# First feed-forward layer of a macaron block: who splits the weights of the routed experts, and when

## The chip, the core and the metric

The kernel runs on one core of a Trainium2 chip. The metric is the device time of one execution in microseconds; the kernel before takes 506.77 us (median of 3 runs, 506.55 to 506.98). The engines are TensorE (PE in the profile, with its weight loads as PEld), VectorE (DVE), ScalarE (ACT), GpSimd (POOL) and SyncE (SP), which here only issues transfers.

## What is computed

A block in macaron form: half a feed-forward layer, an attention layer with gated slots, and half a feed-forward layer again, on 2048 tokens of width 128. The same feed-forward weights serve both times.

```python
x = x + 0.5 * ffn(layernorm(x))
x = x + attention(layernorm(x))
x = x + 0.5 * ffn(layernorm(x))

def ffn(x):                      # 1 shared expert, 8 routed ones, inner width 256
    shared = (silu(x @ shared_gate.T) * (x @ shared_up.T)) @ shared_down.T
    probs = sigmoid(x @ router_w.T + routing_bias)
    scores, indices = top_k(probs, 2)          # w: the normed scores, 0 for experts not chosen
    g = silu(einsum('th,ehi->tei', x, gate_w))
    u = einsum('th,ehi->tei', x, up_w)
    return shared + einsum('tei,eih,te->th', g * u, down_w, w)
```

## The kernel before

All nine experts (E = 9, number 0 is the shared one) are computed densely for all tokens. To keep float32 accuracy with float16 matmuls, each factor is held as two float16 parts, a high one and the rest: `xt_hi`, `xt_lo` for the tokens, `w_hi[:, e]`, `w_lo[:, e]` for the 768 columns of expert e's weights, `h_hi`, `h_lo` for the hidden values. Each product is three matmuls (hi by hi, lo weights by hi, hi weights by lo).

The weights arrive as float32 in a ring `wf` of three slots (WF = 3; expert e in slot e % 3), loaded by transfers that SP issues. They are split once, in the first layer (f = 0). Expert 0 is split by ACT (`w_hi = 64 w`, line 282) and DVE (`w_lo = 64 w - w_hi`, line 693) in `split_first`. Experts 1 to 8 are split by POOL, each in three instructions on 128x768: scale (line 559, into `wsc`), cast to `w_hi` (561), subtract into `w_lo` (563). POOL starts on them as soon as the four inverse deviations of the layer norm are done. A slot of the ring is free again when `wscaled` says that POOL has scaled out of it. Behind the experts POOL splits the weights of the attention layer and clears some tiles.

The layer runs over experts, over four groups g of 512 tokens, and over two halves ih of the inner width. I count these halves u = 8e + 2g + ih. For one half:

- PE computes gate and up into two banks (`unit`, lines 1143 to 1145, six matmuls of 512 columns), and between two units one half of an earlier group's down projection (`down_half`, line 1131, 12 matmuls of 128 columns). `unit` u waits for `h` of u - 2 (semaphore `hmul_done`), `down_half` for `h_lo` of both halves of its group (`hlo_done`).
- ACT applies silu to the gate (`gate_s`, 313), and once DVE has formed the product, rounds it to `h_hi` (318).
- DVE adds an earlier down projection to `x` (`add_half`, 796, two instructions), forms `h` (807), and then `h_lo` of the half before (813).

Each engine runs its instructions in the order in which the code stands. For expert 0 the routing is sewn into DVE's work (max, indices, sums, `pick`, weights `wts`, lines 748 to 788; the semaphore `route_step` counts its eight steps). In the first layer, experts 1 to 7 are a hardware loop (`Fori`) on each engine and expert 8 is written out; the second layer has the same code without any weights to split, and its routed experts are all in the loop. PE waits before expert e of the first layer for `wlo_done` of that expert.

Of the kernel before, what the change touches and what calls it, by code (L numbers as in the profile page):

```python
# [15 lines left out]
ALU = mybir.AluOpType  # L16
ACT = mybir.ActivationFunctionType
# [8 lines left out]
D = 128  # L26
# [5 lines left out]
E = ER + 1  # L32
# [16 lines left out]
WF = 3  # L49
BY_DVE = (1, 1, 2)  # L50
# [37 lines left out]
def macaron_kernel(nc, x_in, consts, w_ffn, w_router, router_bias, w_qkvg, w_low, w_slots, w_out, gnorm, out):  # L88
# [3 lines left out]
    with ExitStack() as ctx:  # L92
# [131 lines left out]
        wscaled, whi_done, wlo_done, wr_split = sem("wscaled"), sem("whi_done"), sem("wlo_done"), sem("wr_split")  # L224
        var_done, shift_done = sem("var_done"), sem("shift_done")
# [21 lines left out]
        def _(sp):  # L247
# [6 lines left out]
            for e in range(1, E):  # L254
                if e == WF:
                    sp.wait_ge(wlo0_done, 1)
                elif e > WF:
                    sp.wait_ge(wscaled, e - WF)
# [15 lines left out]
        def _(act):  # L274
            act.dma_start(wf[:, 0, :], w_ffn[0]).then_inc(experts_loaded[0], 16)

            def split_first():
# [4 lines left out]
                act.activation(w_hi[:, 0, :], wf[:, 0, :], ACT.Copy, scale=WS).then_inc(whi0_done, 1)  # L282

# [41 lines left out]
            def ffn(f):  # L325
                for g in range(NG):
                    step(f, 0, g, True)

                with act.Fori(1, E - 1 if f == 0 else E) as e:
                    for g in range(NG):  # L330
                        step(f, e, g, False)
                if f == 0:
# [200 lines left out]
        def _(pool):  # L533
# [21 lines left out]
            for e in range(1, E):  # L555
                pool.wait_ge(experts_loaded[e], 16)
                if e > 1:
                    pool.wait_ge(wlo_done, e - 1)
                nc.gpsimd.tensor_scalar(wsc[:, :], wf[:, e % WF, :], WS, None, ALU.mult).then_inc(wscaled, 1)
                pool.wait_ge(wscaled, e)  # L560
                nc.gpsimd.tensor_copy(w_hi[:, e, :], wsc[:, :]).then_inc(whi_done, 1)
                pool.wait_ge(whi_done, e)
# [9 lines left out]
            def split(hi, lo, src, scaled, n):  # L572
# [10 lines left out]
                  wsc[:, 0:6 * LOW].rearrange("p (b r) -> p b r", b=3), E - 1)  # L583
            split(wqkvg_hi[:, :], wqkvg_lo[:, :], wqkvg[:, :], wsc[:, 0:4 * D], E)

            def stack_slots():

                rows = slice(0, SLOT_ROWS)
                pool.wait_ge(wlo_done, E + 1)
                nc.gpsimd.tensor_scalar(wsc[rows, 0:2 * HM], wslots[rows, :], WS, None, ALU.mult).then_inc(wscaled, 1)  # L590
                pool.wait_ge(wscaled, E + 2)
                nc.gpsimd.tensor_copy(wslots_hi[rows, :], wsc[rows, 0:2 * HM]).then_inc(whi_done, 1)
                pool.wait_ge(whi_done, E + 2)
# [3 lines left out]
                pool.wait_ge(wscaled, E + 3)  # L597
# [6 lines left out]
            pool.wait_ge(wlo_done, E + 2)  # L604
# [80 lines left out]
        def _(dve):  # L685
            nc.vector.memset(wts[:, :, 0:1], 0.5 / (WS * HS)).then_inc(shared_set, 1)

            def split_first():
# [4 lines left out]
                nc.vector.scalar_tensor_tensor(w_lo[:, 0, :], wf[:, 0, :], WS, w_hi[:, 0, :], ALU.mult, ALU.subtract).then_inc(wlo0_done, 1)  # L693

# [134 lines left out]
            def ffn(f):  # L829
                step(f, 0, 0, None, (route_best, None))  # L830
                step(f, 0, 1, None, (route_which, route_sum))
                step(f, 0, 2, None, (route_inverse, route_share))
                step(f, 0, 3, None, (route_pick, route_weigh))
                route_weights(f)
                routed(f, 8)
                with dve.Fori(1, E - 1 if f == 0 else E) as e:
                    for g in range(NG):
                        step(f, e, g, e - 1)
                if f == 0:

# [242 lines left out]
        def _(pe):  # L1083
# [63 lines left out]
            def ffn(f):  # L1147
# [10 lines left out]
                with pe.Fori(1, E - 1 if f == 0 else E) as e:  # L1158
# [304 lines left out]
```

## Time and profile before

| | |
|---|---|
| median of 3 runs | 506.77 us |
| profiled execution | 506.91 us, of which 504.9 us span |
| busy, share of the span | PE 88%, DVE 86%, ACT 63%, POOL 33% |
| the same, last chain of work | PE 55%, DVE 20%, ACT 10%, no cause shown ("issue") 8% |
| mean granted TensorE clock | 0.97 of full speed |

The span is what the engines took between the first and the last instruction; about 2 us of the execution lie outside. A row of the profile gives start or stretch, busy time and, in square brackets, how long the engine stood idle before the instruction and what released it.

### The profile page before, as it was taken

The page shows a single profiled execution, that of the slowest core. Times are in us where ns is not written, and L with a number is a line of the kernel's source. Part 1 is how long each engine was busy: PE and PEld are TensorE (multiplying, and loading weights), DVE is VectorE, ACT ScalarE, POOL GpSimd, SP SyncE. Part 2 cuts the span into 40 slices and gives each one's busy share as a digit, 9 for nine tenths or more (in the row PEclk, how much of TensorE's full clock was granted, in tenths as well). Part 3 has the DMA queues.
Part 4 walks back from the last instruction along what each step waited for, and adds up shares of the span by engine and source line. Part 5 has one row for each costly group of instructions (what it writes and reads, how often), then busy time and mean ns, then how long its engine had stood idle before and what let it go on. Part 6 is the DMA issues. An engine that isn't in the chain of part 4 may idle for free.

```text
span 504.9 us, 12339 instructions
## 1 busy us (share of the span) xinstructions
PE 446.7 (88%) x3879; PEld 313.0 (62%) x3895; DVE 433.5 (86%) x1139; ACT 316.5 (63%) x683; POOL 166.0 (33%) x199
## 2 busy tenths in 40 slices
PE   0787899999999775999999999975899999999996
PEld 0444566666666463788888888764456666666664
DVE  3699999999999963799999999975899999999996
ACT  3544455555555476889898989845555555555553
POOL 2999990000000236466666666633000000000000
PEclk9999999999999987799999999995999999999999
DMA  6222000000000000000000000000000000000002
GB/s 214 87 70 81 1 1 0 0 0 0 0 0 1 1 2 0 2 0 1 1 1 0 0 0 0 0 1 1 1 1 2 0 0 0 0 0 0 0 0 83
DMA packets 6697, 6.98 MB, mean 14 GB/s; under 512 B 818, under 2 KB 5170, under 8 KB 6676
## 3 DMA queue, kind: packets, MB, share of 16 engines
q1 hardware_dynamic: 6532, 6.33, 4.2%
q10 hardware_dynamic: 144, 0.39, 0.2%
q8 instruction: 11, 0.18, 0.2%
q14 instruction: 10, 0.08, 0.1%
HBM read 5.67 MB, written 1.05 MB: 13 GB/s over the span
## 4 chain that ended last, share of the span: by engine, by line
PE 55%; DVE 20%; ACT 10%; issue 8%; POOL 4%; DMA 1%; DVEq 1%; POOLq 0%; ACTq 0%
PE bank L1131 16%; PE bank L1143 10%; PE bank L1145 10%; PE bank L1144 10%; DVE h L807 4%; DVE h_lo L813 2%; ACT gate_s L313 2%; ACT qk_t L382 2%; DVE x L796 2%; DVE stats L705 1%; DVE pz L937 1%; PE bank L1325 1%; POOL rstd L543 1%; ACT slot_b L362 1%; ACT h_hi L318 1%
## 5 line engine op out<-in xcount | busy, mean ns | idle before, releaser
L318 ACT ACTIVATE h_hi<-h 128x512 f16<-128x512 f32 x144 | 90.7, 630 | 133.0 <-DVE h L807 133.0
L807 DVE SCALAR_TENSOR_TENSOR h<-bank,gate_s 128x512 f32<-128x512 f32 x144 | 99.4, 690 | 25.5 <-ACT gate_s L313 19.7
L1131 PE MATMUL bank<-w_hi,h_hi 128*128 (+1 forms) x576 | 104.9, 219 | 15.1 <-DVE h_lo L813 10.4
L1143 PE MATMUL bank<-xt_hi,w_hi 128*128 128x512 f16 x288 | 110.6, 384 | 0.0
L1144 PE MATMUL bank<-xt_hi,w_lo 128*128 128x512 f16 x288 | 110.4, 383 | 0.0
L1145 PE MATMUL bank<-xt_lo,w_hi 128*128 128x512 f16 x288 | 110.2, 383 | 0.0
L1131 PE MATMUL bank<-w_hi,h_lo 128*128 (+1 forms) x576 | 104.4, 219 | 0.0
L1131 PE MATMUL bank<-w_lo,h_hi 128*128 (+1 forms) x576 | 104.4, 219 | 0.0
L813 DVE TENSOR_TENSOR h_lo<-h,h_hi 128x512 f16<-128x512 f32 x144 | 102.4, 711 | 0.1
L796 DVE SCALAR_TENSOR_TENSOR x<-bank,wts,x 128x128 f32<-128x128 f32 x288 | 86.5, 343 | 1.3 <-PE bank L1131 0.9
L313 ACT ACTIVATE gate_s<-bank 128x512 f32<-128x512 f32 x144 | 83.4, 579 | 0.0
L1131 PEld LDWEIGHTS bank<-w_hi,h_hi 128*128 128x128 f16 x576 | 56.1, 97 | 39.9 <-DVE h_lo L813 13.1
L1131 PEld LDWEIGHTS bank<-w_lo,h_hi 128*128 128x128 f16 x576 | 56.3, 98 | 12.0
L1131 PEld LDWEIGHTS bank<-w_hi,h_lo 128*128 128x128 f16 x576 | 56.3, 98 | 0.0
L1145 PEld LDWEIGHTS bank<-xt_lo,w_hi 128*128 (+1 forms) x288 | 28.5, 99 | 34.8 <-issue 1.7
L541 POOL TENSOR_SCALAR var_e<-mv 128x4 f32<-128x4 f32 x12 | 3.4, 283 | 114.1 <-issue 93.7
L1143 PEld LDWEIGHTS bank<-xt_hi,w_hi 128*128 (+1 forms) x288 | 28.4, 99 | 19.3 <-issue 1.3
L1144 PEld LDWEIGHTS bank<-xt_hi,w_lo 128*128 (+1 forms) x288 | 28.4, 99 | 18.1 <-issue 1.1
L1098 PE MATMUL bank<-cst,xn 128*128 128x128 f32 x48 | 11.5, 392 | 14.6 <-ACT xn L290 14.6
L290 ACT ACTIVATE xn<-x,shift,rstd 128x128 f32<-128x128 f32 x32 | 13.6, 483 | 14.1 <-DVE shift L716 13.8
L620 POOL TENSOR_TENSOR slot_r<-slots,slot_b 128x512 f32<-128x512 f32 x16 | 18.5, 1158 | 8.9 <-ACT slot_b L362 5.9
L625 POOL TENSOR_TENSOR slot_b<-slot_r,slot_b 128x512 bf16<-128x512 f32 x16 | 18.4, 1153 | 3.5 <-ACT slot_b L367 3.5
(160 smaller groups left out, 851.7 us busy)
## 6 DMA issues: line engine op xcount, KB each, us to landing
wf<-in_w_ffn SPq DMA_DIRECT2D x8, 384.0 KB, 3.1
x<-in_x SPq DMA_DIRECT2D x4, 256.0 KB, 4.8
out_dram<-x SPq DMA_DIRECT2D x4, 256.0 KB, 2.3
cst<-in_consts SPq DMA_DIRECT2D x1, 455.0 KB, 5.1
wf<-in_w_ffn ACTq DMA_DIRECT2D x1, 384.0 KB, 4.0
wqkvg<-in_w_qkvg SPq DMA_DIRECT2D x1, 256.0 KB
wslots<-in_w_slots SPq DMA_DIRECT2D x3, 64.0 KB
wo<-in_w_out SPq DMA_DIRECT2D x1, 64.0 KB
```

The source lines that it names most:

```text
L290: i = act.activation(xn[:, g % 2, c, :], x[:, g * GT + c, :], ACT.Identity, bias=shift[:, g, c:c + 1], scale=rstd[:, g, c:c + 1])
L313: act.activation(gate_s[:, ih, :], gate_ps[ih][:, :], ACT.Silu, scale=1.0 / (XS * WS)).then_inc(silu_done, 1)
L318: act.activation(h_hi[:, g, ih, :], h32[:, ih, :], ACT.Copy).then_inc(hhi_done, 1)
L620: nc.gpsimd.tensor_tensor(slot_r[:, :], slots[:, p, :], slot_b1[:, p, :], ALU.subtract).then_inc(S["slots_rest"], 1)
L625: nc.gpsimd.tensor_tensor(slot_b3[:, p, :], slot_r[:, :], slot_b2[:, p, :], ALU.subtract).then_inc(S["slots_b3"], 1)
L796: i = nc.vector.scalar_tensor_tensor(x[:, t, :], down_ps[j][:, c % 2 * P:(c % 2 + 1) * P], wts[:, t, e:e + 1] if isinstance(e, int) else w ...
L807: nc.vector.scalar_tensor_tensor(h32[:, ih, :], up_ps[ih][:, :], HS / (XS * WS), gate_s[:, ih, :], ALU.mult, ALU.mult).then_inc(hmul_done, 1)
L813: nc.vector.tensor_tensor(h_lo[:, g, ih, :], h32[:, ih, :], h_hi[:, g, ih, :], ALU.subtract).then_inc(hlo_done, 1)
L1131: i = mm(dst, hp[:, g, ih, c * P:(c + 1) * P], wcols(wp, e, at, D), start=(k == 0), stop=(k == 3 * IH - 1))
L1143: mm(ps[:, :], wcols(w_hi, e, at, P), xt_hi[:, ts], start=True, stop=False)
L1144: mm(ps[:, :], wcols(w_lo, e, at, P), xt_hi[:, ts], start=False, stop=False)
L1145: mm(ps[:, :], wcols(w_hi, e, at, P), xt_lo[:, ts], start=False, stop=True).then_inc(done, 1)
```

## The change

With BY_ACT = 2, experts 1 and 2 are split as expert 0 is: `w_hi` by ACT and `w_lo` by DVE, in a new `split_expert(e)`. Expert 1 is split while expert 0 is computed, expert 2 while expert 1 is. ACT does its part behind the second group (g == 1), DVE behind the third (g == 2). POOL splits experts 3 to 8, and waits first for `route_step` 8, the last step of the routing. The transfers of experts 4 and 5 wait for DVE's splits of experts 1 and 2 (`elo_done`), those of 6 to 8 for POOL's scaling of 3 to 5. Experts 1 and 2 are written out in the first layer on ACT, DVE and PE, and the hardware loop begins at expert 3. The rest of the diff renumbers semaphore counts.

```diff
@@ -47,6 +47,7 @@
 WS = 64.0
 HS = 16.0
 WF = 3
+BY_ACT = 2
 BY_DVE = (1, 1, 2)
 SPF = NG * E
 
@@ -255,7 +257,10 @@
                 if e == WF:
                     sp.wait_ge(wlo0_done, 1)
                 elif e > WF:
-                    sp.wait_ge(wscaled, e - WF)
+                    if e - WF <= BY_ACT:
+                        sp.wait_ge(elo_done, e - WF)
+                    else:
+                        sp.wait_ge(wscaled, e - WF - BY_ACT)
                 sp.dma_start(wf[:, e % WF, :], w_ffn[e]).then_inc(experts_loaded[e], 16)
             for dst, src in ((wqkvg, w_qkvg), (wlow, w_low), (wo, w_out), (gn, gnorm)):
                 sp.dma_start(dst[:, :], src).then_inc(attn_loaded, 16)
@@ -280,6 +285,11 @@
                 act.activation(wr_hi[:, :], wr[:, :], ACT.Copy, scale=WS).then_inc(wr_hi_done, 1)
                 act.wait_ge(experts_loaded[0], 16)
                 act.activation(w_hi[:, 0, :], wf[:, 0, :], ACT.Copy, scale=WS).then_inc(whi0_done, 1)
+
+            def split_expert(e):
+
+                act.wait_ge(experts_loaded[e], 16)
+                act.activation(w_hi[:, e, :], wf[:, e % WF, :], ACT.Copy, scale=WS).then_inc(ehi_done, 1)
 
             def apply(k, g):
 
@@ -325,11 +335,21 @@
             def ffn(f):
                 for g in range(NG):
                     step(f, 0, g, True)
-
-                with act.Fori(1, E - 1 if f == 0 else E) as e:
-                    for g in range(NG):
-                        step(f, e, g, False)
-                if f == 0:
+                    if f == 0 and g == 1:
+                        split_expert(1)
+                if f:
+                    with act.Fori(1, E) as e:
+                        for g in range(NG):
+                            step(f, e, g, False)
+                else:
+                    for e in range(1, BY_ACT + 1):
+                        for g in range(NG):
+                            step(f, e, g, False)
+                            if g == 1 and e < BY_ACT:
+                                split_expert(e + 1)
+                    with act.Fori(BY_ACT + 1, E - 1) as e:
+                        for g in range(NG):
+                            step(f, e, g, False)
                     for g in range(NG):
                         step(f, E - 1, g, False)
 
@@ -552,14 +572,16 @@
             tokens(0, 0, NG)
 
 
-            for e in range(1, E):
+            pool.wait_ge(route_step, 8)
+            for e in range(BY_ACT + 1, E):
+                n = e - BY_ACT - 1
                 pool.wait_ge(experts_loaded[e], 16)
-                if e > 1:
-                    pool.wait_ge(wlo_done, e - 1)
+                if n:
+                    pool.wait_ge(wlo_done, n)
                 nc.gpsimd.tensor_scalar(wsc[:, :], wf[:, e % WF, :], WS, None, ALU.mult).then_inc(wscaled, 1)
-                pool.wait_ge(wscaled, e)
+                pool.wait_ge(wscaled, n + 1)
                 nc.gpsimd.tensor_copy(w_hi[:, e, :], wsc[:, :]).then_inc(whi_done, 1)
-                pool.wait_ge(whi_done, e)
+                pool.wait_ge(whi_done, n + 1)
                 nc.gpsimd.tensor_tensor(w_lo[:, e, :], wsc[:, :], w_hi[:, e, :], ALU.subtract).then_inc(wlo_done, 1)
 
             def root_o(c, p, n):
...
@@ -691,6 +713,11 @@
                 nc.vector.scalar_tensor_tensor(wr_lo[:, :], wr[:, :], WS, wr_hi[:, :], ALU.mult, ALU.subtract).then_inc(wr_split, 1)
                 dve.wait_ge(whi0_done, 1)
                 nc.vector.scalar_tensor_tensor(w_lo[:, 0, :], wf[:, 0, :], WS, w_hi[:, 0, :], ALU.mult, ALU.subtract).then_inc(wlo0_done, 1)
+
+            def split_expert(e):
+
+                dve.wait_ge(ehi_done, e)
+                nc.vector.scalar_tensor_tensor(w_lo[:, e, :], wf[:, e % WF, :], WS, w_hi[:, e, :], ALU.mult, ALU.subtract).then_inc(elo_done, 1)
 
             def moments(f, g):
@@ -830,14 +857,24 @@
                 step(f, 0, 0, None, (route_best, None))
                 step(f, 0, 1, None, (route_which, route_sum))
                 step(f, 0, 2, None, (route_inverse, route_share))
+                if f == 0:
+                    split_expert(1)
                 step(f, 0, 3, None, (route_pick, route_weigh))
                 route_weights(f)
                 routed(f, 8)
-                with dve.Fori(1, E - 1 if f == 0 else E) as e:
-                    for g in range(NG):
-                        step(f, e, g, e - 1)
-                if f == 0:
-
+                if f:
+                    with dve.Fori(1, E) as e:
+                        for g in range(NG):
+                            step(f, e, g, e - 1)
+                else:
+                    for e in range(1, BY_ACT + 1):
+                        for g in range(NG):
+                            step(f, e, g, e - 1)
+                            if g == 2 and e < BY_ACT:
+                                split_expert(e + 1)
+                    with dve.Fori(BY_ACT + 1, E - 1) as e:
+                        for g in range(NG):
+                            step(f, e, g, e - 1)
                     for g in range(NG):
                         step(f, E - 1, g, E - 2)
                         if g == 2:
@@ -1155,12 +1192,16 @@
                     unit(f, 0, g, 1, g == 0)
                     if g >= 1:
                         down_half(f, 0, g - 1, 0)
-                with pe.Fori(1, E - 1 if f == 0 else E) as e:
+                if f == 0:
+                    for e in range(1, BY_ACT + 1):
+                        pe.wait_ge(elo_done, e)
+                        step(f, e, e - 1)
+                with pe.Fori(BY_ACT + 1 if f == 0 else 1, E - 1 if f == 0 else E) as e:
                     if f == 0:
-                        pe.wait_ge(wlo_done, e)
+                        pe.wait_ge(wlo_done, e - BY_ACT)
                     step(f, e, e - 1)
                 if f == 0:
-                    pe.wait_ge(wlo_done, E - 1)
+                    pe.wait_ge(wlo_done, E - 1 - BY_ACT)
                     step(f, E - 1, E - 2)
                 down_half(f, E - 1, NG - 2, 1)
                 for j in range(2):
```

Three places show what moves. On ACT, in expert 0, behind the rounding of the second group's second half (names: `h_hi` the rounded hidden values, `gate_s` silu of the gate, `w_hi` the high part of weights). Before:

```order
L313 ACTIVATE gate_s<-bank 128x512 [waits gate_done,hmul_done]
L318 ACTIVATE h_hi<-h 128x512 [waits hmul_done]
L313 ACTIVATE gate_s<-bank 128x512 [waits gate_done,hmul_done]
L318 ACTIVATE h_hi<-h 128x512 [waits hmul_done]
L313 ACTIVATE gate_s<-bank 128x512 [waits gate_done,hmul_done]
```

and with the change:

```order
L323 ACTIVATE gate_s<-bank 128x512 [waits gate_done,hmul_done]
L328 ACTIVATE h_hi<-h 128x512 [waits hmul_done]
L292 ACTIVATE w_hi<-wf 128x768 [waits expert1_loaded]
L323 ACTIVATE gate_s<-bank 128x512 [waits gate_done,hmul_done]
L328 ACTIVATE h_hi<-h 128x512 [waits hmul_done]
```

The cast of expert 1's 768 columns now stands between the last `h_hi` of the second group and the first `gate_s` of the third.

On DVE, in expert 0, at the end of the third group (`share` is a step of the routing, `x` the tokens, `w_lo` the low part of weights). Before:

```order
L813 TENSOR_TENSOR h_lo<-h,h_hi 128x512 [waits hhi_done]
L768 SCALAR_TENSOR_TENSOR share<-top,top_inv 128x32 [waits route_step]
L796 SCALAR_TENSOR_TENSOR x<-bank,wts,x 128x128 [waits down_done]
L796 SCALAR_TENSOR_TENSOR x<-bank,wts,x 128x128
L807 SCALAR_TENSOR_TENSOR h<-bank,gate_s 128x512 [waits hlo_done,up_done,silu_done]
```

and with the change:

```order
L840 TENSOR_TENSOR h_lo<-h,h_hi 128x512 [waits hhi_done]
L795 SCALAR_TENSOR_TENSOR share<-top,top_inv 128x32 [waits route_step]
L720 SCALAR_TENSOR_TENSOR w_lo<-wf,w_hi 128x768 [waits ehi_done]
L823 SCALAR_TENSOR_TENSOR x<-bank,wts,x 128x128 [waits down_done]
L823 SCALAR_TENSOR_TENSOR x<-bank,wts,x 128x128
```

The subtraction for expert 1 now stands between `share` and the next two additions to `x`; the same instruction, for expert 2, stands at the end of the third group of expert 1.

On POOL, behind the four steps of the layer norm (`rstd`). Before:

```order
L541 TENSOR_SCALAR var_e<-mv 128x4 [waits rstd_done,mv_done]
L543 TENSOR_TENSOR rstd<-var_e,power 128x4 [waits var_done]
L559 TENSOR_SCALAR wsc<-wf 128x768 [waits expert1_loaded]
L561 CAST w_hi<-wsc 128x768 [waits wscaled]
L563 TENSOR_TENSOR w_lo<-wsc,w_hi 128x768 [waits whi_done]
L559 TENSOR_SCALAR wsc<-wf 128x768 [waits wlo_done,expert2_loaded]
```

and with the change:

```order
L561 TENSOR_SCALAR var_e<-mv 128x4 [waits rstd_done,mv_done]
L563 TENSOR_TENSOR rstd<-var_e,power 128x4 [waits var_done]
L581 TENSOR_SCALAR wsc<-wf 128x768 [waits expert3_loaded,route_step]
L583 CAST w_hi<-wsc 128x768 [waits wscaled]
L585 TENSOR_TENSOR w_lo<-wsc,w_hi 128x768 [waits whi_done]
L581 TENSOR_SCALAR wsc<-wf 128x768 [waits wlo_done,expert4_loaded]
```

The scaling that was the first of eight now is that of expert 3, and it waits for `route_step`. Six experts follow each other there in place of eight.

## Rows read from the trace of the kernel before

**Rows 1.** Page, costliest groups of instructions: busy us, mean ns, idle before and its releaser.

```profile
L807 DVE SCALAR_TENSOR_TENSOR h<-bank,gate_s 128x512 f32<-128x512 f32 x144 | 99.4, 690 | 25.5 <-ACT gate_s L313 19.7
...
L313 ACT ACTIVATE gate_s<-bank 128x512 f32<-128x512 f32 x144 | 83.4, 579 | 0.0
```

**Rows 2.** Four stretches: length, then busy us of PE, PEld, DVE, ACT, POOL.

```profile
21.07:45.87 24.80, 19.40 (x139) 9.89 (x135) 21.23 (x86) 11.71 (x21) 23.40 (x15) 1.00 0.31 89
45.87:72.26 26.39, 24.65 (x219) 15.12 (x220) 24.95 (x50) 13.72 (x26) 24.75 (x19) 1.00 0.00 2
352.34:374.38 22.04, 19.18 (x138) 9.92 (x136) 18.42 (x86) 11.71 (x21) 0.00 (x0) 0.93 0.00 1
374.38:398.43 24.05, 24.05 (x219) 15.28 (x220) 22.07 (x50) 13.72 (x26) 0.00 (x0) 1.00 0.00 1
```

**Rows 3.** Timeline of POOL, first layer: start, duration (us).

```profile
15.78 2.30 POOL L559 TENSOR_SCALAR wsc<-wf 128x768 f32<-128x768 f32 x1
...
47.40 2.38 POOL L559 TENSOR_SCALAR wsc<-wf 128x768 f32<-128x768 f32 x1 [0.16 <-POOL w_lo L563]
...
50.76 1.64 POOL L563 TENSOR_TENSOR w_lo<-wsc,w_hi 128x768 f16<-128x768 f32 x1
52.56 2.38 POOL L559 TENSOR_SCALAR wsc<-wf 128x768 f32<-128x768 f32 x1 [0.16 <-POOL w_lo L563]
55.00 0.82 POOL L561 CAST w_hi<-wsc 128x768 f16<-128x768 f32 x1
55.91 1.64 POOL L563 TENSOR_TENSOR w_lo<-wsc,w_hi 128x768 f16<-128x768 f32 x1
```

**Rows 4.** Timeline of DVE, first layer.

```profile
15.12 0.95 DVE L693 SCALAR_TENSOR_TENSOR w_lo<-wf,w_hi 128x768 f16<-128x768 f32 x1
15.99 0.78 DVE L716 SCALAR_TENSOR_TENSOR shift<-mv,rstd 128x4 f32<-128x4 f32 x1
...
48.99 0.68 DVE L813 TENSOR_TENSOR h_lo<-h,h_hi 128x512 f16<-128x512 f32 x1
...
50.95 2.00 DVE L813 TENSOR_TENSOR h_lo<-h,h_hi 128x512 f16<-128x512 f32 x1
...
53.39 0.67 DVE L807 SCALAR_TENSOR_TENSOR h<-bank,gate_s 128x512 f32<-128x512 f32 x1
...
55.34 0.69 DVE L807 SCALAR_TENSOR_TENSOR h<-bank,gate_s 128x512 f32<-128x512 f32 x1 [0.15 <-ACT gate_s L313]
55.95 2.15 DVE L813 TENSOR_TENSOR h_lo<-h,h_hi 128x512 f16<-128x512 f32 x1
```

**Rows 5.** Timeline of DVE, before and in the second layer.

```profile
347.68 0.16 DVE L716 SCALAR_TENSOR_TENSOR shift<-mv,rstd 128x4 f32<-128x4 f32 x1 [0.38 <-POOL rstd L543]
...
371.77 0.29 DVE L788 TENSOR_TENSOR wts<-pick 128x128 f32<-128x128 f32 x1
372.44 0.61 DVE L796 SCALAR_TENSOR_TENSOR x<-bank,wts,x 128x128 f32<-128x128 f32 x2 [0.39 <-PE bank L1131]
```

**Rows 6.** Timeline of ACT, both layers.

```profile
9.40 0.83 ACT L282 ACTIVATE w_hi<-wf 128x768 f16<-128x768 f32 x1
...
364.90 0.63 ACT L318 ACTIVATE h_hi<-h 128x512 f16<-128x512 f32 x1 [0.79 <-DVE h L807]
365.43 0.58 ACT L313 ACTIVATE gate_s<-bank 128x512 f32<-128x512 f32 x1
366.77 0.63 ACT L318 ACTIVATE h_hi<-h 128x512 f16<-128x512 f32 x1 [0.76 <-DVE h L807]
```

**Rows 7.** Chain of waits in the first layer, PE alone: start, us.

```profile
147.22 0.73 PE bank L1131 x12
...
151.21 0.67 PE bank L1131 x12
...
153.18 0.67 PE bank L1131 x12
```

**Rows 8.** Page, transfers: KB each, us from issue to landing.

```profile
wf<-in_w_ffn SPq DMA_DIRECT2D x8, 384.0 KB, 3.1
```

More of the change, by code:

```diff
@@ L224, in macaron_kernel @@
         wscaled, whi_done, wlo_done, wr_split = sem("wscaled"), sem("whi_done"), sem("wlo_done"), sem("wr_split")
+        ehi_done, elo_done = sem("ehi_done"), sem("elo_done")
         var_done, shift_done = sem("var_done"), sem("shift_done")
@@ L582, in _ @@
             split(wlow_hi[:, :, :], wlow_lo[:, :, :], wlow[:, :].unsqueeze(1).broadcast_to([P, 3, 2 * LOW]),
-                  wsc[:, 0:6 * LOW].rearrange("p (b r) -> p b r", b=3), E - 1)
-            split(wqkvg_hi[:, :], wqkvg_lo[:, :], wqkvg[:, :], wsc[:, 0:4 * D], E)
+                  wsc[:, 0:6 * LOW].rearrange("p (b r) -> p b r", b=3), E - 1 - BY_ACT)
+            split(wqkvg_hi[:, :], wqkvg_lo[:, :], wqkvg[:, :], wsc[:, 0:4 * D], E - BY_ACT)
             def stack_slots():
                 rows = slice(0, SLOT_ROWS)
-                pool.wait_ge(wlo_done, E + 1)
+                pool.wait_ge(wlo_done, E + 1 - BY_ACT)
                 nc.gpsimd.tensor_scalar(wsc[rows, 0:2 * HM], wslots[rows, :], WS, None, ALU.mult).then_inc(wscaled, 1)
-                pool.wait_ge(wscaled, E + 2)
+                pool.wait_ge(wscaled, E + 2 - BY_ACT)
                 nc.gpsimd.tensor_copy(wslots_hi[rows, :], wsc[rows, 0:2 * HM]).then_inc(whi_done, 1)
-                pool.wait_ge(whi_done, E + 2)
+                pool.wait_ge(whi_done, E + 2 - BY_ACT)
                 nc.gpsimd.tensor_scalar(wslots[rows, :], wslots_hi[rows, :], cst[rows, C_PART:C_PART + 1], None, ALU.mult)
@@ L596, in stack_slots @@
                                         ALU.mult).then_inc(wscaled, 1)
-                pool.wait_ge(wscaled, E + 3)
+                pool.wait_ge(wscaled, E + 3 - BY_ACT)
                 nc.gpsimd.tensor_tensor(wslots_st[rows, :], wsc[rows, 0:2 * HM], wslots[rows, :], ALU.add).then_inc(wlo_done, 1)
@@ L601, in _ @@
             stack_slots()
-            pool.wait_ge(wlo_done, E + 2)
+            pool.wait_ge(wlo_done, E + 2 - BY_ACT)
             nc.gpsimd.memset(low_st[6 * LOW:P, :], 1.0).then_inc(ones_set, 1)
@@ L1188, in prepare @@
                 if g == 0:
-                    pe.wait_ge(wlo_done, E + 1)
+                    pe.wait_ge(wlo_done, E + 1 - BY_ACT)
                     pe.wait_ge(added, 2 * SPF)
@@ L1219, in slot_logits @@
                 else:
-                    pe.wait_ge(wlo_done, E + 2)
+                    pe.wait_ge(wlo_done, E + 2 - BY_ACT)
                     pe.wait_ge(S["low_lo_done"], NG)
```

## The prediction

> **What bounds the kernel now.** I read the page first: PE and DVE are both busy nearly all the time, and the first layer is where the change acts, so I compared it with the second one, which runs the same code with POOL silent. The windows [rows 2] show this: from the first unit of expert 0 to the first down projection behind the routing (21.07 to 45.87) the first layer takes 24.80 us, the second one 22.04. The twelve halves behind it take 26.39 against 24.05. (The third last column is the granted clock; at 0.93 in the second layer's route stage it makes that stretch, if anything, too long as a measure.) So POOL costs 2.76 us during the routing and 2.34 us behind it, 5.10 together, and PE has no gap any more once POOL is quiet (24.05 busy of 24.05).
>
> Where this comes from stands in the timelines. `h_lo` at 48.99 takes 0.68 us, at 50.95 it takes 2.00 and at 55.95 2.15 [rows 4]. POOL's subtractions for experts 7 and 8 began just before these two, at 50.76 and 55.91 [rows 3]. `h_lo` was done about 1.5 us + 0.6 after the subtraction began in both cases, so DVE was kept out for 1.5 us. I call this a hit. `h_lo` reads `h` and `h_hi`, both in SBUF; `h` itself, which reads PSUM and one SBUF tile, shows no such stretch. POOL's scaling keeps DVE out only at its start: `shift` at 15.99 takes 0.78 beside a scaling from 15.78 and 0.16 elsewhere [rows 3 to 5], yet `h_lo` at 48.99 lies inside the scaling from 47.40 and isn't stretched.
>
> Behind the routing a half lasts 1.965 us on PE (151.21 to 153.18 [rows 7]). DVE has 0.6 + 0.6 + 0.52 = 1.72 of work in it. The loop over ACT (`h`, `h_hi`, next `gate_s`, next `h`) takes 1.87 where the code is written out (`h_hi` at 364.90 and 366.77, in expert 0 [rows 6]), and up to 1.95 inside the hardware loop (53.39 to 55.34, [rows 4]). ACT never waits for the gate (idle 0.0 before `gate_s`) and DVE mostly for ACT [rows 1]. So all three are close to the bound. A delay on ACT or DVE costs PE what is over about 0.35 us, and only 0.05 to 0.1 per half is won back.
>
> **The change, part by part.** Everything is counted as lateness against a first layer without POOL's work.
>
> *Before the first unit.* Today `shift` of the last group waits 0.65 us for the first scaling (0.78 - 0.16 [rows 4, 5]), and behind it come ACT's `xn`, PE's transposes, `xt_lo`, the router and the first unit in one chain. With POOL waiting, this goes: the lateness of today is 0.65 + 5.10 = 5.75. Bounds: 0 if the chain had another leg, 0.65 if not. I take 0.65.
>
> *Expert 1's split.* ACT's cast took 0.83 us [rows 6], about 0.74 from start to start. It stands between `h_hi` and `gate_s`, and ACT is in the loop, so `h` of half 4 comes 0.70 later. DVE's subtraction took 0.87 from start to start (15.12 to 15.99 [rows 4]); during the routing DVE has no idle time, so that is full price: 1.56. Bounds 0.87 (ACT's part hidden) and 1.61. The weights are ready some 2.5 us ahead of PE's first unit of expert 1.
>
> *Loop entry.* Between `wts` and the next `x` the second layer shows 0.38 us (371.77 + 0.29 to 372.44 [rows 5]) at which DVE enters the hardware loop. Written out, it shrinks to what other steps of the routing show, some hundredths: -0.35, bounds -0.38 and 0. Two passes less of the loop, at 0.06 each (0.73 for 0.67 at 147.22 [rows 7]): -0.12.
>
> *Expert 2's split.* The same pair in expert 1, where DVE has about 0.15 idle per half and PE 0.35 of cover. ACT +0.74 and DVE +0.87 less cover and idle time: following halves 11 to 15 gives PE two gaps of 0.54, so 1.08. Bounds: 0.4, if a hit falls in the same halves and hides ACT's part, and 1.27.
>
> *Six experts on POOL, now all behind the routing.* This is the large term. POOL's series is scaling, cast, subtraction. After a hit at time r the next subtraction is issued at r + 3.64, since the scaling first waits for the `h_lo` just let go (52.27 = 50.76 + 1.51, to 55.91 [rows 3]). The second `h_lo` after it comes at r + 1.12 + 1.87 + 0.6 = r + 3.59 in written-out code, and at r + 3.68 in the hardware loop. Today the latter holds and POOL wins by 0.04 us (55.91 against 55.95). In experts 1 and 2, now written out, DVE would win by 0.05: POOL then waits and `h_lo` of the next half is only about 0.2 late, which is covered. But then the halves are back at PE's pace, two of them 3.93 us, which puts `h_lo` behind 3.64, and the next subtraction wins again. So I expect about every second one to hit. A hit costs 1.5 - 0.35 = 1.15 or a little more; today's two cost 2.34, 1.17 each. Bounds: none of six, and all six (7.0). For the series by hand: experts 3 and 4 one hit between them; expert 5 starts afresh, when its load has landed, 3.1 us [rows 8] behind DVE's subtraction for expert 2, and its subtraction comes within 0.1 us of an `h_lo`; experts 6 to 8 follow it without a pause and give one or two. I take three hits, 3.5.
>
> *The rest* of POOL's list (attention weights, clearing) moves to about 75 to 100 us. Its tiles are narrower than 768 columns, so that what they hold back is mostly under PE's cover: 0.1, bounds 0 and 0.6. POOL is wanted next for the second layer norm, at the end of the layer. No weights are late: expert 2's are split nearly 2 us before PE's first unit with them, those of experts 3 to 8 over 10 us before. SP's transfers for experts 5 to 8 queue up behind `elo_done` 2, and the attention weights behind them, with the same margin.
>
> Sum of lateness: 1.56 - 0.35 - 0.12 + 1.08 + 3.5 + 0.1 = 5.8, against 5.75 today. The change removes the contention in the routing (3.4 us) and pays it back in work on the two engines that bound the layer and in three or so hits. From the profiled execution's 506.91, which is 0.14 above the median shown, I get 506.96, from the median 506.8. Since two of the three uncertain collisions lean to POOL, I put it at 507.0.
>
> The Trainium skill (SBUF — State Buffer, Who interferes with whom) says that a VectorE instruction with two SBUF inputs and a GpSimd instruction that reads SBUF exclude each other for the whole instruction, whichever issues first. For cast and subtraction the trace agrees (hit 1.5 of 1.64 us). For the scaling it does not: `h_lo` at 48.99 ran inside one. By the page's rule each of six scalings would hold an `h_lo` back by up to a further 1 us, and the sum would be some 5 us higher.
>
> **The rivals.** *A, slower: POOL wins nearly every time.* What speaks for it: both times that POOL's series ran on without a pause behind the routing (experts 7 and 8) it hit. Each hit sets the phase of the next, and a lead of 0.05 us is less than I can trust. Five hits give 5.85 for the term and 509.3, six give 510.5. It decides from the fourth hit on: four give 508.2. Against it: the written-out code is faster per half than the loop in which both were seen, and expert 5 begins at a new phase. Chance of four or more: 0.36.
>
> *B, faster: DVE mostly wins.* One hit gives 504.7, two 505.8. For it: all eight series and the rest cost 5.1 us today [rows 2], less than five hits would, so that some cost little; and a wait for a load breaks the series. Against it: after a cheap collision the pace of PE leads back into a hit. Chance 0.26.
>
> *C, faster by another way: the split's price is smaller,* with ACT's 0.7 or the second pair hidden under a hit or under PE's cover. 1.56 + 1.08 would fall to about 1.3, so three hits would give 505.7. Chance 0.04. That all scalings lock DVE out in full, as a mechanism here, would need `h_lo` at 48.99 to be an exception; it would give about 512: 0.01.
>
> *D, the change does nothing here* because PE bounds the layer and hides it all. The windows speak against it: PE is idle 5.4 us of 24.80 in the route stage. The forecast ends at no change by balance, not by cover: 0.33.
>
> **How the numbers follow.** About 0.2%, 1.0 us, is what a measurement of this kernel can tell from no change. With each hit at 1.17 us the time is 503.5 + 1.17 per hit. Only three hits fall within 0.2%. Forecast 0.33, faster 0.30 (B, C), slower 0.37 (A and the scaling case). The likeliest single case is three hits, 507.0; its own range with the bounds of the splits is 505.9 to 508.0. Signs of both kinds are likely, so the range goes from between one and two hits with a cheap split (504.8) to five hits (509.4).
>
> **What would show it.** In the profile of the changed kernel: `shift` of the last group 0.16 us and the first unit at about 20.4 instead of 21.07; no stretched routing steps; the stretch from the first unit to the first down projection behind the routing 23.1 to 23.4 us instead of 24.80; in expert 1 two gaps of PE around the subtraction; three `h_lo` of 1.5 us and more between 43 and 75 us. It is wrong if the number of these long `h_lo` isn't 3, if the splits find cover, or if PE waits for `elo_done`.

## The result, and the profile after

The changed kernel takes 506.28 us (median of 20 runs, 504.6 to 507.8), the kernel before, run beside it, 508.01 us (20 runs, 506.55 to 512.1). The ratio is 0.9963 (95% interval 0.9949 to 0.9977): 1.9 us faster. The forecast was no change at 507.0, range 504.8 to 509.4. The time lies in the range; the direction was missed. All ratios here and below are to the kernel before, run beside the kernel in question, and are estimated from all runs of both, so that they can differ from the ratio of the medians by a tenth or two of a per cent.

The page of the changed kernel, its first line and the two groups that answer to [rows 1]:

```profile
span 503.0 us, 12219 instructions
...
L834 DVE SCALAR_TENSOR_TENSOR h<-bank,gate_s 128x512 f32<-128x512 f32 x144 | 99.4, 690 | 26.4 <-ACT gate_s L323 19.4
...
L323 ACT ACTIVATE gate_s<-bank 128x512 f32<-128x512 f32 x144 | 83.6, 581 | 0.1
```

The windows that answer to [rows 2], from the first unit (now 20.32) to the first down projection behind the routing, and the next twelve halves:

```profile
20.32:44.22 23.90, 20.39 (x139) 10.26 (x136) 19.32 (x87) 12.54 (x22) 1.88 (x1) 1.00 0.05 17
44.22:70.43 26.21, 24.25 (x220) 14.82 (x221) 24.97 (x51) 14.45 (x26) 18.59 (x13) 1.00 0.27 85
```

The routing went from 24.80 to 23.90 us, with POOL busy for 1.9 us of it in place of 23.4; the halves behind it from 26.39 to 26.21. The splits stand where the order said. ACT's timeline, expert 1 and expert 2:

```profile
31.68 0.63 ACT L328 ACTIVATE h_hi<-h 128x512 f16<-128x512 f32 x1 [2.25 <-DVE h L834]
32.21 0.83 ACT L292 ACTIVATE w_hi<-wf 128x768 f16<-128x768 f32 x1
32.95 0.58 ACT L323 ACTIVATE gate_s<-bank 128x512 f32<-128x512 f32 x1
...
49.71 0.83 ACT L292 ACTIVATE w_hi<-wf 128x768 f16<-128x768 f32 x1
```

And the hits, by DVE's timeline:

```profile
15.87 0.15 DVE L743 SCALAR_TENSOR_TENSOR shift<-mv,rstd 128x4 f32<-128x4 f32 x1
...
23.15 0.69 DVE L834 SCALAR_TENSOR_TENSOR h<-bank,gate_s 128x512 f32<-128x512 f32 x1 [2.36 <-PE bank L1182]
...
25.71 0.69 DVE L834 SCALAR_TENSOR_TENSOR h<-bank,gate_s 128x512 f32<-128x512 f32 x1 [0.78 <-PE bank L1182]
...
51.66 1.51 DVE L840 TENSOR_TENSOR h_lo<-h,h_hi 128x512 f16<-128x512 f32 x1
...
54.82 0.95 DVE L720 SCALAR_TENSOR_TENSOR w_lo<-wf,w_hi 128x768 f16<-128x768 f32 x1
...
62.42 2.09 DVE L840 TENSOR_TENSOR h_lo<-h,h_hi 128x512 f16<-128x512 f32 x1
...
79.08 1.86 DVE L840 TENSOR_TENSOR h_lo<-h,h_hi 128x512 f16<-128x512 f32 x1
```

POOL's subtractions for experts 4, 5 and 8 begin just before the three long `h_lo`:

```profile
50.99 1.64 POOL L585 TENSOR_TENSOR w_lo<-wsc,w_hi 128x768 f16<-128x768 f32 x1
...
62.32 1.64 POOL L585 TENSOR_TENSOR w_lo<-wsc,w_hi 128x768 f16<-128x768 f32 x1
...
78.76 1.65 POOL L585 TENSOR_TENSOR w_lo<-wsc,w_hi 128x768 f16<-128x768 f32 x1
```

`shift` is short again and `h` of half 0 comes at 23.15 instead of 23.90. But `h` of half 1 comes 2.56 us behind it, not 1.87, released by PE: TensorE went on at half speed for longer, and 0.69 of the gain is gone at once. This reading rests on the matmuls, not on the profile's clock column, which says 1.00 here: those of 512 columns start 0.43 us apart until 24.96 in this profile and until 23.58 in that of before, and 0.22 apart later, and 0.43 is also their distance where the column says 0.50. Three `h_lo` of 1.5 us or more follow, the number forecast; the third lies behind the stretch of 43 to 75 us that was named for them.

**How executions differ.** One profile of each kernel doesn't explain 1.9 us, so both were profiled again, unchanged. I read the start of each `h` in the timelines; h(n) is that of half n. Lateness at half n is h(n) - h(0) less the same difference in the second layer of the first profile (17.81 us at half 8; at half 40 POOL is quiet in all). All in us:

| kernel | h(0) | lateness at 8 | h(40) | last h of layer 1 | from there to layer 2 | span |
|---|---|---|---|---|---|---|
| before | 23.90 | 2.74 | 109.95 | 171.79 | 183.37 | 504.9 |
| before again | 24.01 | 6.33 | 113.57 | 175.46 | 181.79 | 507.0 |
| before again, 2 | 24.04 | 2.74 | 110.47 | 172.33 | 183.94 | 506.0 |
| before again, 3 | 23.89 | 2.73 | 110.29 | 172.15 | 183.99 | 505.9 |
| changed | 23.15 | 1.86 | 109.08 | 170.92 | 182.31 | 503.0 |
| changed again | 23.25 | 1.85 | 109.30 | 171.13 | 182.10 | 503.0 |
| changed again, 2 | 23.35 | 1.86 | 109.48 | 171.32 | 184.28 | 505.8 |
| changed again, 3 | 23.27 | 1.17 | 108.71 | 170.55 | 183.67 | 504.1 |

The first profile of before, on which the prediction rests, has the shortest first layer of four. The stretch between the layers, whose code is the same, varies by over 2 us for either kernel. On the mean of four profiles h(40) is 1.9 us earlier with the change (109.14 against 111.07), or 1.1 if the second profile of before is left out; the stretch between the layers differs by 0.2.

### The profile page after: what moved, and what is told of

It reads as the page before. It is cut to its first block, busy times and chain, and to the rows that moved or that the text cites. A ratio compares the mean times of both kernels' runs of the same rounds, so it can differ in the third digit from the quotient of the medians.

```text
span 503.0 us, 12219 instructions
## 1 busy us (share of the span) xinstructions
PE 449.0 (89%) x3895; PEld 313.2 (62%) x3895; DVE 432.4 (86%) x1141; ACT 317.4 (63%) x685; POOL 156.3 (31%) x193
## 3 DMA queue, kind: packets, MB, share of 16 engines
q1 hardware_dynamic: 6532, 6.33, 4.0%
## 4 chain that ended last, share of the span: by engine, by line
PE 54%; DVE 20%; ACT 13%; issue 8%; POOL 3%; DMA 1%; DVEq 1%; ACTq 0%; POOLq 0%
PE bank L1168 14%; PE bank L1182 9%; PE bank L1180 9%; PE bank L1181 9%; DVE h L834 6%; ACT gate_s L323 3%; DVE h_lo L840 3%; DVE x L823 2%; DVE stats L732 1%; ACT qk_t L402 1%; PE bank L1366 1%; ACT h_hi L328 1%; PE bank L1319 1%; PE bank L1326 1%; PE bank L1274 1%
## 5 line engine op out<-in xcount | busy, mean ns | idle before, releaser
L581 POOL TENSOR_SCALAR wsc<-wf 128x768 f32<-128x768 f32 x6 | 13.8, 2306 | 33.9 <-DVE wts L815 26.8
```

## The experiments

**The repeats.** No edit.

> The kernel before, unchanged, profiled in another execution. Theory 1 (the difference of the two profiled spans, 1.9 us, is 0.9 in the first layer and 1.0 of it the moment at which TensorE's clock rose between the layers): this profile differs from the first by up to 1.5 us, and the lateness of the first layer, counted in halves, is again 5.1 us within one hit of 1.2. Theory 2 (the times are steady and the whole 1.9 us is the change): the profile repeats the first within 0.3 us everywhere.

> The kernel before once more, for a third profile of its route stage. If the first profile (lateness 2.74 at half 8) was the usual one, this shows 2.4 to 3.1. If the stage depends on when TensorE's clock rises and on how POOL's series happens to fall, it shows yet another value between 2 and 7, and the median of the times (507.9) lies above the first profile's 506.9 for that reason.

> The kernel before, a fourth profile: first layer at half 40 at 110.0, 110.5 or 113.6, as in the three before, or between; the time between the layers 181.8, 183.4 or 183.9 again, not tied to the first.

> The changed kernel, unchanged, profiled in another execution. Theory 1: its first layer shows two to four hits again, but not all at the same halves, since two of the collisions are decided by 0.05 us or less; the lateness moves by whole hits (4 to 6 us), and the stretch between the layers by about 1 us with the clock. Theory 2: the same three hits at 51.7, 62.4 and 79.1 us and a span of 503.0.

> The changed kernel, another profile. Two profiles had 182.3 and 182.1 us from the last h of the first layer to the first of the second, which would make its median 505; it is 506.3. If the time between the layers varies by the moment of TensorE's clock, for either kernel, this profile or the next shows about 184 there, with the first layer at half 40 within 0.3 us of 109.2.

> As the last: first layer at half 40 within 0.3 us of 109.2 (its collisions repeat), the time between the layers 182 or 184.

Measured: before 508.18 (12 runs), 508.08 (12 runs) and 507.86 (one run); changed 505.14 (12 runs, ratio 0.9953, 0.9934 to 0.9972), 507.82 and 505.95 (one run each). The supposition of steady times falls, but the other one held only in part: the lateness of before again was 8.6, not 5.1 within one hit, and the three hits of the changed kernel fell at the same halves in its second profile (the fifth expert's moved to the sixth in the third and fourth). The third and fourth profiles of before stayed within what was expected of them, at half 8 and half 40; of the changed kernel's, the third did (109.48 and 184.28), the fourth was 0.5 us early at half 40 (108.71), as TensorE lost nothing at half 1. In the second profile of before a hit fell into the routing:

```profile
26.57 0.69 DVE L807 SCALAR_TENSOR_TENSOR h<-bank,gate_s 128x512 f32<-128x512 f32 x1 [0.78 <-PE bank L1145]
...
29.05 2.10 DVE L813 TENSOR_TENSOR h_lo<-h,h_hi 128x512 f16<-128x512 f32 x1
...
34.49 1.61 DVE L759 CAST top_af<-top_at 128x32 f32<-128x32 uint32 x1
```

POOL's subtraction for expert 3 was issued at 28.96 there. TensorE's matmuls stayed slow until 25.8 in place of 23.6, which put half 1 0.69 us late, as in most of the changed kernel; the collisions then fell differently, and the stage cost 3.6 us more. That the late clock moved them is argued from this one profile: 0.39 and 0.32 us at half 1, in the third and fourth, left nothing at half 8. Without POOL in the routing the 0.69 stays 0.69. The changed kernel's first layer stays within 0.8 us in four profiles, that of before spreads over 3.7.

The third and fourth profiles of before have the lateness of the first at half 8, but from half 9 to half 10 it grows by 1.5 us, with no long `h_lo` there. At the end of the routing PE waits 2.6 us in every profile of before but the second, where it is 2.3. In the first profile TensorE then went on at full clock. In the third its granted clock was 0.53 from 46.0 to 49.5, where the first has 1.00, and `h` of half 10 waited for PE:

```profile
46.00 0.23 PE L1131 MATMUL bank<-w_hi,h_hi 128*128 x1 [2.61 <-DVE h_lo L813]
...
50.01 0.69 DVE L807 SCALAR_TENSOR_TENSOR h<-bank,gate_s 128x512 f32<-128x512 f32 x1 [1.56 <-PE bank L1145]
```

The windows of the third profile and of the first (the third last column is the granted clock):

```profile
46.00:49.50 3.50, 3.50 (x18) 2.00 (x19) 2.29 (x6) 1.74 (x4) 3.34 (x2) 0.53 0.02 5
```

```profile
46.00:49.50 3.50, 3.50 (x35) 2.29 (x34) 3.27 (x7) 1.80 (x4) 3.34 (x2) 1.00 0.02 5
```

The second and fourth profiles show the same drop to 1.2 GHz (granted clock 0.50 at 51 and at 47 us). In the changed kernel PE waits 0.6 us at this place, and the clock stays at 1.00 in all four profiles. Behind the drop the subtraction for expert 7 falls after an `h_lo` in place of before it and hits nothing, so that the third profile is only 0.4 us later than the first at half 40.

Between the layers: windows of the changed kernel (first profile), then of before again, 2.

```profile
180.00:184.00 4.00, 3.28 (x37) 2.87 (x38) 2.37 (x6) 4.00 (x10) 0.84 (x1) 1.00 0.02 4
184.00:186.00 2.00, 2.00 (x29) 1.68 (x27) 1.46 (x3) 1.93 (x5) 1.67 (x4) 1.00 0.00 0
```

```profile
180.00:184.00 4.00, 1.69 (x8) 1.07 (x7) 2.97 (x14) 3.20 (x9) 1.34 (x2) 0.84 0.01 2
184.00:186.00 2.00, 2.00 (x17) 1.71 (x16) 1.38 (x2) 1.19 (x4) 0.00 (x0) 0.50 0.00 0
```

In the second of these, PE issued 17 instructions in 184 to 186 at 1.2 GHz, in the first 29 at 2.4. The two changed profiles with 182 us between the layers have this stage at full clock; the one with 184.3 has it at 1.2 GHz. So this share, which makes up 1.1 of the 1.9 us between the first two profiles, comes and goes for both kernels.

**The collisions.** POOL's subtraction is a memset (the low parts of experts 3 to 8 are left out), so that it reads no SBUF:

```diff
-nc.gpsimd.tensor_tensor(w_lo[:, e, :], wsc[:, :], w_hi[:, e, :], ALU.subtract).then_inc(wlo_done, 1)
+nc.gpsimd.memset(w_lo[:, e, :], 0.0).then_inc(wlo_done, 1)
```

> The changed kernel, in which POOL's subtraction for experts 3 to 8 is a memset of the same tile: it leaves out the low part of these weights, and reads no SBUF. If the stretched h_lo are a lock between two engines that both read SBUF, the three hits go (lateness at half 30 from 4.9 to about 2.5, time 2.5 us less than the changed kernel). If GpSimd's activity as such, or its writes, hold VectorE back, they stay and the time too.

Measured 504.63 us, ratio 0.9923 (0.9897 to 0.9950), 1.7 us below the changed kernel's median in place of 2.5; lateness at half 40 is 2.70 in place of 4.98, no `h_lo` above 1.0 us. The three hits cost 2.3 us. (Its profiled execution had a span of 503.0 all the same: 184.5 us between the layers.) The memset is also shorter than the subtraction, so that the hits could have gone because the instructions no longer meet. They do meet, and `h_lo` isn't held:

```profile
61.69 0.74 POOL L585 MEMSET w_lo<- 128x768 f16 x1
```

```profile
61.80 0.68 DVE L840 TENSOR_TENSOR h_lo<-h,h_hi 128x512 f16<-128x512 f32 x1
```

This profile has the same 0.69 at half 1 as the changed kernel's first one, so that the two can be compared half by half, and it shows the split of expert 2 by itself: 0.57 at half 12 and 0.63 at half 14.

**POOL without the wait.** `pool.wait_ge(route_step, 8)` is taken out of the changed kernel.

> The changed kernel without POOL's wait for the routing: POOL splits expert 3 from 15.6 us on, and waits for the loads of 4 and 5. Theory A (the gain is that the routing is free of POOL): the route stage gets one series, expert 3, some 0.4 to 0.8 us; behind it one series less stands, so one possible hit of 1.2 us less: within 1 us of the changed kernel, either side. Theory B (the wait itself matters little, what counts is that two experts are off POOL): 0.3 to 1.2 us faster than the changed kernel.

Measured 507.65 us, ratio 0.9993 (0.9973 to 1.0013), 1.4 us above the changed kernel. Theory B falls, and theory A's bound of 1 us was too narrow. In the profile the lateness at half 40 is 5.30, 0.3 above the changed kernel's; but TensorE's slow start took only 0.12 of it, in place of 0.69, so that POOL's work in the routing and behind it cost 0.9 us more (5.2 against 4.3).

**POOL out of the routing, no splits on ACT and DVE.** In the kernel before:

```diff
 for e in range(1, E):
+    if e == 2:
+        pool.wait_ge(route_step, 8)
     pool.wait_ge(experts_loaded[e], 16)
```

> The kernel before, in which POOL splits expert 1 before the first unit as now, and waits for the end of the routing before expert 2. It takes POOL out of the routing, as the change does, without giving ACT and DVE any splitting. Theory A (the gain of the change is that the routing is free of POOL's collisions, which cost 2.7 to 6.3 us in the two profiles of before): lateness at half 8 is 0.7 or less (TensorE's slow first units alone), against 1.85 with the change; behind it seven series in or near the hardware loop hit up to seven times, 1.2 each, so lateness at half 40 is 6 to 9 and the time is that of before or up to 2 us more. Theory B (what counts is that two of eight series are gone from POOL): the routing gains nothing, lateness at half 8 stays at 2.7 or more.

Measured 511.37 us, ratio 1.0056 (1.0035 to 1.0076): slower, by 3.5 us of the medians where 2 was the most expected. Lateness at half 8 is 0.47, at half 40 8.8. Seven series, seven hits. POOL's and DVE's timelines of this kernel:

```profile
55.05 1.65 POOL L565 TENSOR_TENSOR w_lo<-wsc,w_hi 128x768 f16<-128x768 f32 x1
...
60.21 1.65 POOL L565 TENSOR_TENSOR w_lo<-wsc,w_hi 128x768 f16<-128x768 f32 x1
```

```profile
55.09 2.16 DVE L815 TENSOR_TENSOR h_lo<-h,h_hi 128x512 f16<-128x512 f32 x1
...
60.24 2.16 DVE L815 TENSOR_TENSOR h_lo<-h,h_hi 128x512 f16<-128x512 f32 x1
```

POOL is 0.03 or 0.04 us ahead each time and the period is 5.16 us: the lock step of rival A is real, in the hardware loop. Freeing the routing gains 2.3 us at half 8 and loses 6 behind it. PE's wait at the end of the routing is 0.8 us here, and the clock stays at 1.00.

**The written-out code alone.** In the kernel before, experts 1 and 2 are written out on ACT, DVE and PE as the change does (ACT shown), nothing else:

```diff
-with act.Fori(1, E - 1 if f == 0 else E) as e:
+if f == 0:
+    for e in range(1, 3):
+        for g in range(NG):
+            step(f, e, g, False)
+with act.Fori(3 if f == 0 else 1, E - 1 if f == 0 else E) as e:
```

> The kernel before with experts 1 and 2 written out in the first layer, nothing else changed. My step that written-out code lets h_lo win the close collisions: the series of experts 7 and 8 (subtractions near 50.8 and 55.9 us) cost one hit in place of two, and entering expert 1 takes 0.35 less: lateness from half 8 to half 40 1.2 or less in place of 2.4. Rival (the loop does not matter, each series behind another one hits): 2.3 again. The route stage may differ by itself, as it did between the two profiles of before.

Measured 506.82 us (504.0 to 508.9), ratio 0.9965 (0.9937 to 0.9992): the ratio of the whole change, with an interval twice as wide (the medians differ by 1.0 us). Lateness grows by 1.6 from half 8 to 40, over the bound of 1.2. But 1.5 of it comes at half 10, where the granted clock is 0.50 behind PE's wait of 2.4 us, as in three profiles of before; collisions cost nearly nothing. The subtractions for experts 7 and 8 are issued at 51.00 and 56.48, at which `h_lo` runs already. Entry into expert 1 took 0.35 less. Beside the profiles of before with this drop and a usual routing, in which the lateness grows by 2.7, that is 1.1 us less.

**Subtractions in halves.** Two instructions of 384 columns in place of one of 768, in the kernel in which POOL only waits out the routing, and in the changed one.

> The same, and POOL's subtraction for each expert is two instructions of 384 columns. Each holds VectorE's h_lo back for 0.8 us at most, less than the 1.36 us between two h_lo. If the second one takes over without letting h_lo in between, nothing changes against the kernel with one instruction. If h_lo gets in between, no h_lo is longer than 1.5 us, a collision costs under 0.5 us, mostly under PE's cover of 0.35, and lateness at half 40 is 1 to 3: 3 to 5 us faster than before.

> The changed kernel with the same two subtractions in place of one. If h_lo gets in between: lateness at half 40 from 5.0 to about 3 (what the two splits on ACT and DVE and the slow first units cost, as in the kernel whose POOL did not read, 2.7), 1.5 to 2 us faster than the changed kernel. If not: the same 5.0.

Measured 506.67 (ratio 0.9971, 0.9952 to 0.9990) and 506.32 (0.9965, 0.9950 to 0.9980). Lateness at half 40 is 4.37 in place of 8.8, and 4.10 in place of 5.0. `h_lo` does get in between, but then often meets the second part too: there are 14 stretched `h_lo` of 0.9 to 1.4 us in the first kernel. Both forecasts were too good: the first kernel is 1.2 us faster than before, not 3 to 5, at a lateness of 4.4 in place of 1 to 3, and the changed kernel gains nothing that the times show. (Of its profile's 4.10 TensorE's slow start is 0.21, so that the gain in the layer is 0.4 us.)

**A pause on POOL.** A memset of 128x384 (`zero16`) between cast and subtraction, in both kernels:

```diff
 nc.gpsimd.tensor_copy(w_hi[:, e, :], wsc[:, :]).then_inc(whi_done, 1)
+nc.gpsimd.memset(zero16[:, :], 0.0)
```

> The kernel whose POOL waits for the routing from expert 2 on (seven hits in a row, 5.155 us apart, each of POOL's subtractions issued 0.04 us before an h_lo), with one memset of 128x384 on POOL between cast and subtraction, 0.3 to 0.4 us of added work. Phase theory (who comes first decides, POOL's series is 3.64 us behind a release, h_lo 3.68 to 3.79): h_lo now comes first each time, no h_lo is longer than 1.0 us, lateness at half 40 is 0.5 to 2 in place of 8.8, and the time 5 us or more below the kernel without the memset: more work on POOL makes it faster. Rival (each of POOL's reading instructions costs VectorE its share however they fall): still about 8.

> The changed kernel with the same memset between cast and subtraction. Phase theory: the hits go or become small, lateness at half 40 from 5.0 to about 3 (splits on ACT and DVE, slow first units), 1.5 to 2 us below the changed kernel. Rival: 5.0 and the same time.

Measured 505.83 (ratio 0.9947, 0.9924 to 0.9971) in place of 511.37, and 506.45 (0.9959, 0.9940 to 0.9977). More work on POOL takes 5.5 us off the first kernel: three hits are left of seven, lateness 4.6 at half 40 (0.5 to 2 was too good). It isn't the amount of POOL's work that costs, but where its subtraction falls. The changed kernel keeps two hits (51.57 and 80.31), and its time is the same. Its lateness of 4.3 has nothing of TensorE's slow start in it; without that the changed kernel has 4.3 too, so that the pause gained nothing there.

**Put together.** POOL waits for the routing from expert 2 on, experts 1 to 3 are written out, ACT and DVE split nothing beyond expert 0.

> The kernel whose POOL waits for the routing from expert 2 on, with experts 1 to 3 written out on ACT, DVE and PE, and no weights split by ACT or DVE beyond expert 0. Seven series as in the kernel with seven hits, but in written-out code. Phase theory with my tie (h_lo 0.05 ahead in written-out code after a hit, behind again once the pace is PE's): about every second one hits, lateness at half 40 is 2.5 to 4.5 in place of 8.8, and 0.09 per half is won back in between; 2 to 4 us faster than before, at or below the changed kernel. Rival (hits follow each other in written-out code too): 7 or more.

Measured 503.90 us (502.0 to 506.1), ratio 0.9917 (0.9888 to 0.9945): 4 us faster than before, 2.4 faster than the changed kernel. Lateness at half 8 is -0.32 (the loop entry is missing), at half 40 0.69, below the 2.5 to 4.5 expected. POOL's and DVE's timelines:

```profile
49.73 2.13 POOL L569 TENSOR_TENSOR w_lo<-wsc,w_hi 128x768 f16<-128x768 f32 x1
...
55.36 1.64 POOL L569 TENSOR_TENSOR w_lo<-wsc,w_hi 128x768 f16<-128x768 f32 x1
```

```profile
49.67 0.68 DVE L819 TENSOR_TENSOR h_lo<-h,h_hi 128x512 f16<-128x512 f32 x1
...
55.57 1.99 DVE L819 TENSOR_TENSOR h_lo<-h,h_hi 128x512 f16<-128x512 f32 x1
```

One subtraction comes 0.06 behind an `h_lo` and waits (2.13 long), the next one 0.21 ahead and hits. Two of seven series hit in full. The rival, hits in a row in written-out code too, falls.

## Why the prediction was wrong

The mechanism was right: the routing without POOL gains, the two splits cost, and POOL's subtractions hit `h_lo` three times. The balance failed on both of its sides. On the side of the change it was the term of the hits, three at 1.17, which came to 2.3 us and not 3.5, and the winning back, which was put at nothing. On the side of before it was today's lateness, read from one execution. The terms in their order, against the profiles:

- *Start, 0.65.* `shift` gave it (h(0) is 0.7 earlier on the mean of four profiles each). TensorE's slow start, of which the step says nothing, takes 0.69, 0.69, 0.69 and 0 at half 1 in the changed kernel, and 0, 0.69, 0.39 and 0.32 in the kernel before. With it the routing took 23.90 us, where 23.1 to 23.4 were forecast.
- *Expert 1's split, 1.56, and loop entry, -0.35.* Right to 0.05: lateness goes 0.69, 1.38 (ACT), 2.22 (DVE), 1.86 (entry), so 0.69 + 0.83 - 0.36. The entry does not vanish but moves to expert 3, where the loop now begins: the memset kernel shows 0.12 at half 24.
- *Expert 2's split, 1.08.* 1.20 in the memset kernel, in two gaps as forecast (0.57 and 0.63).
- *Winning back.* The prediction names 0.05 to 0.1 per half and leaves it out of the sum, but for 0.12 of two passes of the loop. In the written-out halves lateness falls from 1.86 to 1.62, from 3.40 to 3.11 and from 4.28 to 3.87, 0.94 together.
- *Hits, three at 1.17.* The number was right, the price was not: the sum took each as a nearly full hold that stays. `h_lo` is let go 1.5 us after the subtraction began, as forecast, but it comes 0.67, 0.10 and 0.32 us behind that beginning and so loses 0.83, 1.41 and 1.18. Against the memset kernel lateness grows by 0.69, 1.24 and 0.94, 2.9 together, and 0.6 of it is won back: 2.3 is left at half 40, not 3.5. In the two later profiles the hit of expert 5 moves to expert 6, by 0.1 us in what POOL and DVE do, and costs the same.
- *The tie.* It was right in kind: hits follow each other more often in the hardware loop. But the loop is no law: seven of seven hit in one kernel, three of seven with the pause, and in the kernel before the subtraction for expert 6 comes 0.09 us behind an `h_lo` in the loop and waits. In written-out code it is two of seven in the last kernel.
- *The rest, 0.1.* About 0.3 in the memset kernel, at halves 27 and 28, beside POOL's work on the attention weights.
- *Sum.* Lateness of the changed first layer was to be 5.8. At half 40 it was 5.0, and 0.69 of that is TensorE's slow start, which isn't in the sum, so that the sum's own terms came to 4.3. The layer ended some 0.9 us earlier than forecast.
- *Today's lateness, 5.75.* It was read from one execution, the best of four: the others have 0.35, 0.4 and 3.5 more. That one lacks the drop of TensorE's clock at the end of the routing, 1.5 us at half 10 in the third and fourth, part of which is given back by a missed collision. The times say the same: the three on which the forecast stands have a median of 506.77, all twenty 508.01. Against the mean of the four changed profiles, h(40) of the usual ones of before is 0.8 to 1.3 us later, and that of the second 4.4.

So the change is faster for reasons that the runs show one by one, while their shares in the 1.9 us stay open. A routing without POOL is worth 1.4 us: that much is lost when the wait is taken out of the changed kernel and one series comes back into it. PE's wait at the end of the routing is 1.1 us or less in all twelve profiles of kernels in which POOL is quiet during the routing or does one series, and none of them shows a drop of the clock there; with 2.3 to 2.6 us of waiting there four of five do. That the wait brings the drop is only argued from this: no run changed the wait alone, one such wait had no drop behind it, and neither had two of 2.1 and 2.5 us within the routing of the second profile of before. Written-out code makes collisions rarer and wins lateness back: by itself it is 1.0 us faster at the median, and it turns seven hits into two in the last kernel. The splits on ACT and DVE are what the change pays, 1.5 us for expert 1 and 1.2 for expert 2, and they are not needed: POOL can split expert 1 before the routing and the rest after it.

Of the 1.9 us, about 1.1 stand in the first layers of the usual profiles. Whether the rest is all from the rare long routings (one profile of four, 3.5 us; times up to 512) or partly from the stretch between the layers is open: its means over four profiles are 183.3 and 183.1 us, which says that the change hardly shortens it, but four are few. None of the rivals came true. B, at 0.26, had the direction and nearly the time (505.8 for two hits), but not the cause: it needed one or two hits, and there were three, each cheaper than it reckoned. A was right for a kernel that has all its series in the hardware loop. That the time fell into the range owes something to luck, since TensorE's slow start took back 0.69 us of a layer that was 1.5 us better than its sum.

## What to carry to other kernels

Where two engines take turns on one resource, count who comes first in each cycle, not how long each works: with periods that fit, a lead of 0.04 us repeats for seven series and costs 8 us, and a pause or code written out breaks most of it. A hit costs what is left of the other's hold when the second one comes, not the whole of it. Read the state before a change from several profiles; a sum made against one execution is off by as much as that one differs from the usual. When a change bundles a rewrite of the code (here, written out) with a move of work, try the rewrite alone. And look at the granted clock behind each long wait of PE before a step of 1.5 us is put down to a collision.

## What the runs showed of the hardware

VectorE's `h_lo`, with two SBUF inputs, is held for 1.5 us by a GpSimd subtraction of 128x768, not at all by a memset of the same tile and only for the first 0.65 us by its scaling (read from `shift`). Stages of the same code ran at 1.2 or 2.4 GHz from execution to execution: 1.5 us at the end of the routing, behind a wait of PE of 2.3 to 2.6 us, and about 2 us between the layers. The Trainium skill (SBUF — State Buffer, Who interferes with whom) says that an instruction with two SBUF inputs contends with a GpSimd instruction that reads SBUF, not with one that only writes it; the memset bears that out. A single cast on DVE without a second input was held as well (1.61 us at 34.49 in the second profile of before, beside POOL's subtraction from 34.11).
